# A table of expert jobs made and run in three parts, two of them inside the last group

**Profile.** The page is one execution under the profiler, slowest core; times in us unless marked ns, Lnnn a source line. Parts: engine busy times, 40 slices in busy tenths (PEclk is TensorE's granted clock), DMA queues, the critical chain, the costliest instruction groups (busy, mean ns, idle before and its releaser), DMA issues.

```text
span 250.0 us, 5854 instructions
## 1 busy us (share of the span) xinstructions
PE 190.5 (76%) x1322; PEld 152.7 (61%) x1323; DVE 134.7 (54%) x466; ACT 101.0 (40%) x271; POOL 115.4 (46%) x116
## 2 busy tenths in 40 slices
PE   0897999799969955985892006898999999999400
PEld 0343824593549444873892006898999999999300
DVE  0359936988899699775016301333444444443135
ACT  2354016524842453227327001564555565655100
POOL 5028494097378916501731730144444445554600
PEclk9999559997999575896598555999999999999955
DMA  5946597499469801100100452566666766674077
GB/s 147 368 120 189 170 304 244 163 265 388 194 191 344 278 0 33 56 0 0 56 32 0 139 158 50 177 191 168 185 196 183 197 192 193 204 196 125 19 259 244
DMA packets 27805, 41.36 MB, mean 165 GB/s; under 512 B 4195, under 2 KB 13160, under 8 KB 27401
## 3 DMA queue, kind: packets, MB, share of 16 engines
q1 hardware_dynamic: 21280, 30.79, 39.8%
q10 hardware_dynamic: 4172, 6.06, 7.9%
q0 software_dynamic: 2336, 4.31, 5.2%
HBM read 34.18 MB, written 7.42 MB: 166 GB/s over the span
## 4 chain that ended last, share of the span: by engine, by line
PE 64%; DVE 13%; DMA 10%; issue 6%; ACT 3%; POOL 2%; SPq 1%; ACTq 1%; POOLq 0%
PE bank L1001 13%; PE bank L1010 12%; PE bank L846 7%; PE bank L862 4%; PE bank L828 4%; DMA state<-mixed 2%; DVE state L582 2%; PE bank L874 2%; PE bank L866 2%; POOL routed L354 2%; DMA x_sb<-xT 2%; PE bank L817 2%; PE bank L798 2%; DMA state<-routed 2%; DMA w1j<-w 2%
## 5 line engine op out<-in xcount | busy, mean ns | idle before, releaser
L514 ACT ACTIVATE state<-bank,small_sb 128x128 f32<-128x128 f32 x156 | 44.5, 368 | 50.7 <-PE bank L1001 49.7
L378 POOL DMA_INDIRECT mixed<-state,jidx x39 | 38.3, 981 | 52.0 <-DVE state L762 49.2
L354 POOL DMA_INDIRECT routed<-rows,slot x32 | 31.5, 985 | 40.9 <-ACT rows L446 23.3
L1001 PE MATMUL bank<-state,w1j 128*128 128x128 f32 x312 | 42.8, 282 | 0.8 <-DMA w1j<-w 0.8
L338 POOL TENSOR_TENSOR state<-state,k_sb 128x512 f32<-128x512 f32 x29 | 35.8, 1266 | 16.4 <-DMA state<-v_rows 16.4
L1010 PE MATMUL bank<-w,state 128*128 x312 | 41.7, 277 | 0.1
L1001 PEld LDWEIGHTS bank<-state,w1j 128*128 128x128 f32 x312 | 39.6, 199 | 1.1 <-DMA w1j<-w 1.0
L582 DVE TENSOR_TENSOR_SCAN state<-bank,state 128x512 f32<-128x512 f32 x32 | 38.7, 1216 | 0.2
L1010 PEld LDWEIGHTS bank<-w,state 128*128 128x128 f32 x312 | 37.9, 192 | 0.9 <-issue 0.7
L761 DVE COPY jidx<-state 128x1 uint32 (+1 forms) x39 | 6.0, 154 | 43.5 <-PE bank L1012 42.2
L846 PE MATMUL bank<-x1T,wug 128*128 128x128 f32 x128 | 21.9, 324 | 5.8 <-ACT x1T L430 5.8
(11 more groups left out here) (140 smaller groups left out, 273.5 us busy)
## 6 DMA issues: line engine op xcount, KB each, us to landing
state<-v_rows SPq DMA_DIRECT2D x29, 256.0 KB, 5.4
w1j<-w SPq DMA_DIRECT2D x21, 256.0 KB
w1j<-w ACTq DMA_DIRECT2D x18, 256.0 KB
wug<-w_upgate SPq DMA_DIRECT2D x16, 256.0 KB, 5.5
state<-routed SPq DMA_DIRECT2D x39, 65.0 KB
w<-w SPq DMA_DIRECT2D x1, 2048.0 KB, 10.1
wdd<-w_down_d SPq DMA_DIRECT2D x1, 1024.0 KB, 8.5
v_rows<-v_sb SPq DMA_DIRECT2D x4, 256.0 KB, 2.0
```

The lines of the kernel that those rows point to most:

```text
L354: pool.indirect_dma_start(out=routed, out_offset=bass.IndirectOffsetOnAxis(ap=slot[:, g % 2, i, k:k + 1], axis=0), in_=rows[:, g % 2, i, k ...
L378: pool.indirect_dma_start(out=mixed, out_offset=bass.IndirectOffsetOnAxis(ap=jidx[:, r:r + 1], axis=0), in_=res[:, r, :], in_offset=None, ...
L514: last = act.activation(actT[:, r, c * P:(c + 1) * P], J_H[r][:, c * P:(c + 1) * P], ACT.Gelu, bias=b1[:, bass.ds(e * FC + c, 1)])
L1001: last = pe.matmul(J_H[r][:, c * P:(c + 1) * P], w1j[:, r, c * P:(c + 1) * P], jT[:, r, :], start=(c == 0), stop=(c == FC - 1), skip_group ...
```

**Old kernel.**

| | before |
|---|---|
| time, median of 3 (lowest to highest) | 253.31 us (251.39 to 254.55) |
| profiled execution: its own time, its span | 251.85 us, 250.0 us |
| busy, share of the span: TensorE, VectorE, ScalarE, GpSimd | 76%, 54%, 40%, 46% |
| granted TensorE clock, mean | 0.853 |
| TensorE between 132.5 and 152.6 us | busy 0.77 us of 20.1 |
| last part, from the last job's matmul to the end | 232.0 to 250.0 us |

**Reference program.**

```python
x = x + attn(cond(x, cond_8))              # 16 sequences of 128 tokens, width 128; gated linear scan over time
h = cond2(x, cond_8)                       # silu(up) * gate, then down, with one weight set per sequence
logits = h @ router_w.T                    # 8 experts
top2, weights = top_k(logits, 2), softmax  # each token goes to two experts
x = x + sum(weights * (gelu(h @ w1[e].T + b1[e]) @ w2[e].T + b2[e]) for e in top2)
```

**Modification.** The 39 jobs become three phases: 9 jobs from expert tiles that the first two groups fill completely, 6 from tiles full after three groups, and the other 24. VectorE makes one table for each phase, the first during the last group's scan. TensorE runs the first five jobs between the pieces of the last group's second half and the next ten behind it. These 15 use fewer PSUM places: one for the down result, which shares its bank with the transposed input. Their rows and both operands move to buffers that are free by then; all pads are issued by SyncE, behind the loads of job 14; GpSimd interleaves the last group's scatters with results; the last group's SiLU and weights are formed from tanh.

```diff
+PHASES = ((0, 9), (9, 6), (15, JOBS - 15))
+EARLY = PHASES[2][0]
...
+        J_X = B_HK[:, P:2 * P]
+        J_H, J_O = (B_XC, B_A, B_Q), (B_Y, B_ROW[0], B_ROW[1])
...
+        def up_bank(j, r):
+            return (B_A, B_Q)[j % 2] if isinstance(j, int) and j < EARLY else J_H[r]
+        def down_place(j, r):
+            return (B_HK if isinstance(j, int) and j < EARLY else J_O[r])[:, 0:P]
...
+            def load_job(j, r, used):
+                row = sp.value_load(jrow[0:1, bass.ds(j, 1)], min_val=0, max_val=DUMMY)
+                if used is not None:
+                    sp.wait_ge(S["jin_free"], used)
                 sp.dma_start(jin[:, r, :], routed[bass.ds(row, P), :]).then_inc(s_job[r], 16)
 
-            with sp.Fori(0, JOBS // (2 * RING)) as u:
+            for phase, (first, n) in enumerate(PHASES):
+                sp.wait_ge(S["jobs_ready"], phase + 1)
+                if phase == 0:
+                    sp.wait_ge(s_scatter[0], 16 * GB * TOPK)
+                    sp.wait_ge(s_scatter[1], 16 * GB * TOPK)
+                elif phase == 1:
+                    sp.wait_ge(s_scatter[0], 2 * (16 * GB * TOPK))
+                else:
+                    pad_experts(sp)
+                    sp.wait_ge(S["s_padrow"], 16 * (E + 1))
+                    sp.wait_ge(s_scatter[1], 2 * (16 * GB * TOPK))
+                for j in range(first, first + min(n, 2 * RING) if phase == 2 else first + n):
+                    load_job(j, j % RING, j - 2 if j >= RING else None)
+                    if j < EARLY + RING or j % 2 == 1:
+                        load_weights(sp, j, j % RING, j - 2 if j >= RING else None)
...
+            for j in range(4):
+                put(j % RING, j // RING + 1)
+            for i in range(GB):
+                scatter_rows(NG - 1, i)
+                put((4 + i) % RING, (4 + i) // RING + 1)
+            put(8 % RING, 8 // RING + 1)
...
+                    act.activation(silu_sb[:, r, :], bank[:, 0:H2], ACT.Tanh, scale=0.5).then_inc(S["silu_done"], 1)
...
+            g = NG - 1
+            take_y(g)
+            row_weights(g - 1)
+            root(g)
+            row_values(g - 1)
             act.wait_ge(S["jobs_ready"], 1)
-            def next_weights(j, i):
-
-                load_weights(act, j + RING, i % RING, None)
-
-            for j in range(RING):
-                gelu(j, j, None)
+            gelu(0, 0, None)
+            take_x1T(g)
+            gelu(1, 1, None)
+            for n in range(GB):
+                silu(g, n)
+            gelu(2, 2, None)
+            take_c(g, 0)
+            take_c(g, 1)
+            gelu(3, 0, 1)
+            take_c(g, 2)
+            take_c(g, 3)
+            row_values(g)
+            gelu(4, 1, 2)
+            row_weights(g)
+            for j in range(5, EARLY):
+                gelu(j, j % RING, j - 2)
...
+            def tiles_of(phase):
+                if phase < 2:
+                    link(dve.tensor_tensor(cmp16[:, :, :], cnt[:, :].unsqueeze(2).broadcast_to([1, E, NB]),
+                                           jno[0:1, 1:2, 1:NB + 1].broadcast_to([1, E, NB]), ALU.is_ge))
+                else:
+                    link(dve.tensor_tensor(cmp16[:, :, :], cnt[:, :].unsqueeze(2).broadcast_to([1, E, NB]),
+                                           jno[0:1, 1:2, 0:NB].broadcast_to([1, E, NB]), ALU.is_gt))
+                link(dve.reduce_sum(ctiles[:, :], cmp16[:, :, :], AX_X))
+                if phase:
+                    link(dve.tensor_tensor(ctiles[:, :], ctiles[:, :], done[:, 0:E], ALU.subtract))
+            def ends_of(phase):
+                n = PHASES[phase][1]
+                link(dve.tensor_tensor_scan(cends[:, 1:E + 1], ones_e[:, :], ctiles[:, :], 0.0, ALU.mult, ALU.add))
+                if phase < 2:
+                    link(dve.tensor_scalar(cends[:, 1:E + 1], cends[:, 1:E + 1], float(n), None, ALU.min))
+                link(dve.tensor_tensor(taken[:, :], cends[:, 1:E + 1], cends[:, 0:E], ALU.subtract))
+                link(dve.tensor_tensor(onward[:, :], done[:, 1:E + 1], done[:, 0:E], ALU.subtract))
+                link(dve.tensor_tensor(onward[:, :], onward[:, :], taken[:, :], ALU.subtract))
+                link(dve.tensor_scalar(onward[:, :], onward[:, :], float(P), float(REGION), ALU.mult, ALU.add))
+            def rows_of(phase):
+                first, n = PHASES[phase]
+                jn, jx, js = jno[:, 0, 0:n], jex[:, 0:n], jst[:, 0:n]
+                link(dve.tensor_scalar(first_row[:, :], done[:, 0:1], float(P), None, ALU.mult))
+                link(dve.tensor_tensor(jge[:, 0:n, :], cends[:, 1:E + 1].unsqueeze(1).broadcast_to([1, n, E]),
+                                       jn.unsqueeze(2).broadcast_to([1, n, E]), ALU.is_le))
+                link(dve.reduce_sum(jx, jge[:, 0:n, :], AX_X))
+                link(dve.tensor_tensor(jge[:, 0:n, :], jge[:, 0:n, :], onward[:, :].unsqueeze(1).broadcast_to([1, n, E]), ALU.mult))
+                link(dve.reduce_sum(js, jge[:, 0:n, :], AX_X))
+                link(dve.tensor_tensor(js, js, jno[:, 1, 0:n], ALU.add))
+                link(dve.tensor_scalar(jrow[:, first:first + n], js, first_row[:, :], float(DUMMY), ALU.add, ALU.min))
+                if phase < 2:
+                    link(dve.tensor_tensor(done[:, 0:E], done[:, 0:E], taken[:, :], ALU.add))
+                dve.tensor_scalar(jwex[:, first:first + n], jx, float(E - 1), None, ALU.min).then_inc(S["jobs_ready"], 1)
...
                 hidden(p, 0)
+                if p == 2:
+                    tiles_of(0)
                 scan(g, 5)
                 hidden(p, 1)
                 times_q(g, 4)
@@ -705,7 +833,11 @@
                 scan(g, 6)
                 hidden(p, 3)
                 times_q(g, 5)
+                if p == 2:
+                    ends_of(0)
                 scan(g, 7)
+                if p == 2:
+                    rows_of(0)
...
+            job_in(0, 0)
             residual(g)
+            job_in(1, 1)
+            job_in(2, 2)
             for n in range(GB):
                 hidden(g, n)
+            job_out(0, 0, 0)
+            job_in(3, 0)
+            tiles_of(1)
+            ends_of(1)
+            job_out(1, 1, 0)
+            job_in(4, 1)
+            rows_of(1)
+            job_out(2, 2, 0)
+            job_in(5, 2)
             best_two(g)
             places_of_best(g)
             choose(g)
+            job_out(3, 0, 1)
+            job_in(6, 0)
             place(g)
-
-
-            link(dve.tensor_copy(cnt[:, :], B_W[0:1, GB * E:(GB + 1) * E]))
             link(dve.tensor_tensor(padf[:, :], cnt[:, :], rk[0:1, 1, :], ALU.add))
             dve.tensor_copy(padr[:, :], padf[:, :]).then_inc(S["pads_ready"], 1)
-            link(dve.tensor_tensor(cmp16[:, :, :], cnt[:, :].unsqueeze(2).broadcast_to([1, E, NB]),
-                                   jno[0:1, 1:2, 0:NB].broadcast_to([1, E, NB]), ALU.is_gt))
-            link(dve.reduce_sum(ctiles[:, :], cmp16[:, :, :], AX_X))
-            link(dve.tensor_tensor_scan(cends[:, :], ones_e[:, :], ctiles[:, :], 0.0, ALU.mult, ALU.add))
-            jn = jno[:, 0, :]
-            link(dve.tensor_tensor(jge[:, :, :], cends[:, :].unsqueeze(1).broadcast_to([1, JOBS, E]),
-                                   jn.unsqueeze(2).broadcast_to([1, JOBS, E]), ALU.is_le))
-            link(dve.reduce_sum(jex[:, :], jge[:, :, :], AX_X))
-            link(dve.tensor_tensor(jge[:, :, :], jge[:, :, :], ctiles[:, :].unsqueeze(1).broadcast_to([1, JOBS, E]), ALU.mult))
-            link(dve.reduce_sum(jst[:, :], jge[:, :, :], AX_X))
-            link(dve.tensor_tensor(jst[:, :], jn, jst[:, :], ALU.subtract))
-            link(dve.tensor_scalar(jok[:, :], jex[:, :], E - 0.5, float(P), ALU.is_lt, ALU.mult))
-            link(dve.tensor_tensor(jst[:, :], jst[:, :], jok[:, :], ALU.mult))
-            link(dve.tensor_scalar(jtmp[:, :], jex[:, :], float(REGION), None, ALU.mult))
-            link(dve.tensor_tensor(jrow[:, :], jst[:, :], jtmp[:, :], ALU.add))
-            dve.tensor_scalar(jwex[:, :], jex[:, :], float(E - 1), None, ALU.min).then_inc(S["jobs_ready"], 1)
-
-
-            def job_in(j, r):
-                dve.wait_ge(S["pe_jx"], j + 1)
-                dve.tensor_copy(jT[:, r, :], J_X[:, 0:P]).then_inc(S["jT_ready"], 1)
-                meta = jmeta[:, bass.ds(j, 1), :].rearrange("p j c -> p (j c)")
-                dve.tensor_copy(meta[:, 0:1].bitcast(U32), jin[:, r, P:P + 1].bitcast(U32))
-                dve.tensor_copy(meta[:, 1:2], jin[:, r, P + 1:ROW]).then_inc(S["jin_free"], 1)
-
-            def job_out(j, r, t):
-                dve.wait_ge(S["pe_jo"], j + 1)
-                if not (isinstance(t, int) and t == 0):
-                    dve.wait_ge(s_put[r], t * 16)
-                dve.wait_ge(S["jin_free"], j + 1)
-                meta = jmeta[:, bass.ds(j, 1), :].rearrange("p j c -> p (j c)")
-                dve.tensor_copy(jidx[:, r:r + 1], meta[:, 0:1].bitcast(U32)).then_inc(s_put_idx[r], 1)
```

(268 more changed lines are left out.)

28 lines of the change are left out of this document (16 added, 12 removed).

**Outcome.** Run time went up by 6.0%.

The changed kernel takes 268.54 us, median of 4 (266.63 to 271.39), against 252.39 us: the ratio is 1.0602, interval 1.0489 to 1.0716. The profiled execution took 268.97 us, its span is 266.9 us. It is slower, and the prediction's range ended at 255.

A forecast was written before the change was run, and what follows sets the result against it. The prediction took the loop to be bound by TensorE: 24 jobs from near 179 us take 49 (1.96 each, 2 for the way out), ending at 228, not 232; the 18 us ending stays. It predicted 248.0 us, range 240 to 255.

The forecast's parts named there:

- TensorE idles about 24 us before the loop, and the fifteen jobs can go there: Between last group's scan and loop: TensorE has 4.6 us idle, then 19.3; fifteen jobs moved out shorten the loop about 29 us.
- The first table and the five jobs inside the last group cost 2.5 and about 6 us net: Last group: of the first table's 3.6 us, 2.5 show; five jobs some 10 us, less 4 of idle time and faster matmuls.
- Ten jobs behind the group at 2.55 us each: Behind the last group: ten jobs at 2.55 us, because the shared bank makes the next job wait for VectorE's copies.
- No term for the clock: Forecast's only clock effect: faster matmuls inside the last group where the clock was 0.76, within 4 us saved with idle time.
- A stop of 4 us for the third table: Among the early jobs: a 4 us stop while VectorE makes the third table ahead of the fifth result.
- Pads and first loads take 14 us behind job 11's up, 6 of them uncovered: Before phase three: eight pads, 1.27 us or less each, land with its first loads some 14 us after job 11; jobs cover 8.
- The loop begins near 179 us: Start of phase three: the loop's 24 jobs begin near 179 us, take 49 us and end at 228 instead of 232.
- The strongest way to the other side: Rival before the loop: late pads, third table and GpSimd's results behind scatters each stop early jobs fully, 257 us; slower 0.12.

**Why the prediction was wrong.**

The prediction was 248 us, 4 to 5 us saved; the change made the kernel 6 per cent slower. **The main cause: the change put three stops of TensorE between the last group and the loop: a register load in each early job during which nothing runs on TensorE (0.75 us a job), one long table on VectorE ahead of the fifth result, and all eight pads in SyncE's queue between job 14's loads and job 15's. At each stop TensorE idles, and behind some of them it runs at half clock (1.2 GHz, not 2.4). With all three taken away, and the fifteen jobs left where the change put them, the ratio to the kernel before goes from 1.0602 to 0.9854 (248.88 us against 253.36).**

- *TensorE idles about 24 us before the loop, and the fifteen jobs can go there.* Right as to the idle time. But the jobs needed more than it. From job 5's up to job 14's it took 40.0 us, where nine pitches of 2.55 and the stop of 4 give 27. Job 14's up began at 185.6 us, against 182.7 in the kernel before.
- *The first table and the five jobs inside the last group cost 2.5 and about 6 us net.* Right in sum, in part by luck: the last group's second half with its five jobs ended at 141.3 us instead of 132.5, 8.8 us later, against 8.5. But TensorE began it 1.4 us later and not 2.5 (112.2 for 110.8), and it took 7.4 us longer and not 6; the two errors nearly cancel.
- *Ten jobs behind the group at 2.55 us each.* This step failed. At full clock they took 3.49 us each, and about 5.4 at half clock. The prediction counted the matmuls and VectorE's copy, but not the load of the expert's number, which stands behind a wait in TensorE's instruction stream. With that load issued behind the up, nothing else changed, the pitch was 2.73 us, near the estimate, and the kernel took 262.03 us, a ratio of 1.0399.
- *No term for the clock.* The sum let the clock only rise (faster matmuls where it had been 0.76). After the change the granted clock was 0.62 from 144.2 to 166.6 us and 0.56 from 194.2 to 204.3: at the lower of its two levels, 1.2 GHz, down and up took 2.07 and 2.02 us, not 1.15 and 1.11. The clock fell behind idle time each time: behind the 2.0 us in which TensorE waits for the last group's choice of experts, which is none of the three stops (0.56 from 144.2 to 151.5), then behind the third table (0.52 from 155.8 to 166.0), then behind the pads. With all three stops removed it was 1.00 from 141 to 168 us, though that first wait was still there.
- *A stop of 4 us for the third table.* The mechanism was right, the size near: TensorE waited 1.5 us for it in the changed kernel itself and 3.0 in the kernel without the other two stops. There, cutting the table in three brought job 15 forward by 4.7 us, of which 1.4 lie ahead of the table and are the clock's, and the ratio from 1.0144 to 0.9854.
- *Pads and first loads take 14 us behind job 11's up, 6 of them uncovered.* The order was right and the size too small. The eight pads alone took SyncE 10.9 us (1.36 each), 2.1 us passed until they had landed and the rows could be asked for, and then came the rows, a transpose, a bare load and matmuls at half clock: from the weights' issue after job 11's up, at 176.0 us, to job 15's up, at 196.4 us, it was 20.4 us. Job 15 came 10.8 us behind job 14. With the pads spread over jobs 9 to 14, and nothing else changed, it came 3.5 us behind, and the kernel took 259.28 us, a ratio of 1.0357.
- *The loop begins near 179 us.* The prediction's own terms, added to the 132.5 us at which the group ended before, give 176.5; the other 2.5 us stand in no term. The loop's first up began at 196.4.
- *The strongest way to the other side: pads, table and results each stop the early jobs fully, 257 us.* This was what happened, for pads and table; the results behind scatters stopped nothing that the trace shows. Its price was too low by 11.5 us; it too lacked the register load and the clock.

The Trainium skill, on the page Perfetto Trace Analysis, section Sequencer-only Instruction (DRAIN, etc), says that the sequencer takes up the next instruction only when such an instruction's wait and execution are over, and that the wait isn't in the profile. If the register load is taken for one, this trace agrees, with 0.90 us from the end of VectorE's copy to the first matmul, and 0.75 us of it gone when the load stood elsewhere.

What stays open: how much of the time with all three edits still comes from SyncE's pace, how much of each gain is the stop and how much the clock behind it, and why the clock falls behind a stop in one trace and not in another. The 2.0 us wait for the choice of experts stands in the changed kernel and in all four that were made from it; behind it the clock fell in two of the five.

**What to carry to other kernels.**

Work moved into a gap is paid at the pace it has there, not at its pace in the loop: follow one job through every wait of its new order, with the loads that the instruction streams make themselves. Look for a register load between a wait and the work it feeds, and move it behind work already issued. In a queue that serves in order, place what a later stage needs among the loads of the stage before, and cut long chains on a helper engine into parts that fit between the results TensorE waits for.

**What the runs showed that was not expected.**

A register load on TensorE's stream cost nothing in the old loop, where it stands behind an up already issued and the down follows the up without a gap (182.66 and 0.89 us, then 183.55), and 0.75 us per job behind a wait. The timeline doesn't list it, and the list of waits puts 11.3 us of it and its wait down to ScalarE, whose GELU ended 0.04 to 0.25 us earlier by chance of the schedule. Two things decided against the named releaser: the load's own line, which shows it starting as VectorE's copy ends (169.3 us) with the down behind it (170.15), and the kernel with the load moved, where each such wait is 0.47 us and not 1.23 and is put down to VectorE.

A stop's price was more than its length. From job 14's up to job 17's it took 18.7 us with the 5.9 us stop for the pads, and 8.8 us with the pads spread: 9.9 us more, the 4 beyond the stop in matmuls at half clock. The Trainium skill, on the page TensorE: Matmul & The Clock Gate, section What's actually happening, says that the lower clock is the default and that activity releases it; the trace agrees, with a granted clock of 0.56 behind that stop and 1.00 in the full loop.
